# A fused attention and feed-forward block: the first batch's v projections in one piece, its v loads ahead of the stores, slots without loops, and the gate as a hyperbolic tangent

### Which function is being tuned?

```python
# x: (8, 1024, 256) f32; q_w, k_w, v_w: (16, 64, 256); l_w: (256, 1024); W_r, W_k, W_v: (256, 256)
def attn(x):
    q = einsum('bsd,hpd->bhsp', x, q_w) + q_b     # k, v alike
    attn = softmax(einsum('bhqp,bhkp->bhqk', q, k) / sqrt(64), axis=2)   # over the queries
    ctx = einsum('bhqk,bhkp->bqhp', attn, v)
    return ctx.reshape(8, 1024, 1024) @ l_w.T + l_b

def ffn(x):
    x_prev = x shifted by one token, a zero row first
    xr = mu_r * x + (1 - mu_r) * x_prev           # xk alike with mu_k
    r = sigmoid(xr @ W_r)
    return r * (square(relu(xk @ W_k)) @ W_v)

x = x + layernorm(attn(layernorm(x)))
x = x + layernorm(ffn(layernorm(x)))
```

### What does the change do?

Four things change. (1) In the first batch the 12 steps of the two v projections, halved between the third and the fourth side before, are done in one piece in the third side; VectorE adds the bias right behind key tile 8's maxima, into two buffers (`v_out` and `mix`, which nothing else uses then), and the two stores go out one behind the other. (2) The load of the next slot's v is issued at the start of the slot, and not behind the v stores, in the first seven slots of each batch; the eighth, whose next slot needs the tiles just projected, loads behind the stores as before. The two halves of `v_pair` have a semaphore each. (3) The loops over slots are gone: all 64 slots are written out on every engine. (4) The gate is 0.5 + 0.5 tanh(r/2), two activations, where it was 1 / (1 + exp(-r)), two activations and a reciprocal on VectorE. In the first batch the splitting of the next weights (`high_w`, `split_w`) also moves behind the exponentials and scalings of the next slot's second key tile, and so does the wait of TensorE for the low half of xn, to the first side of the next slot.

```diff
         AHEAD:  (w_other_dma, 32), (v_pair_dma, 16)  ->  (w_other_dma, 32), (v_pair_dma[0], 16)
...
         def walk(...):
-            with fori(1, B // 2 - 1) as pair_of_batches:
-                for odd in range(2):
-                    batch(pair_of_batches * 2 + odd, odd)
+            for b in range(2, B - 2):
+                batch(b, b % 2)
             batch(B - 2, 0, xt_last=False)
             first = SLOTS - 8
-            with fori(0, 3) as q:
-                for par in range(2):
-                    slot(Slot(q * 2 + (first + par), B - 1, q * 2 + par, par, 1, pre=False, xt=False))
+            for p in range(6):
+                slot(Slot(first + p, B - 1, p, p % 2, 1, pre=False, xt=False))
...
+        def v_out_tile(s, c):
+            if s.thin and c == V_ORDER[1]:
+                return mix[:, :, :, :].rearrange("p w c t -> p (w c t)")
+            return v_out[:, :]
...
         SyncE, slot(s):
+                early_v = s.more and s.p < PAIRS - 1
                 if s.xt:
                     load_x(s.i + 1)
                 if s.out:
                     load_context(s.i - 8, s.b * 256 + 32, s.i - 7)
+                if early_v and not s.first:
+                    load_v(s.i + 1, 1 - s.par)
                 if s.w:
                     load_w(s.i + 2, (s.p + 2) % PAIRS)
...
+                if s.thin:
+                    move_k(s.i + 1, 1 - s.par, 1)
+                    store_low_context(s.i, s.b, s.p)
...
                 if s.pre:
                     for c in V_ORDER:
-                        store_v(s.i, s.b + 1, s.p, c)
-                if s.qk:
+                        store_v(s.i, s.b + 1, s.p, c, v_out_tile(s, c))
+                if s.qk and not s.thin:
                     move_k(s.i + 1, 1 - s.par, 1)
-                if s.more:
+                if not s.more:
+                    load_tail()
+                elif not s.thin:
+                    store_low_context(s.i, s.b, s.p)
+                if s.more and not early_v:
                     if s.pre:
                         sp.wait_ge(v_out_dma, s.i * 32 + 48)
                         sp.sem_inc(sp_passed, 1)
                     load_v(s.i + 1, 1 - s.par)
-                    store_low_context(s.i, s.b, s.p)
-                else:
-                    load_tail()
...
         GpSimd, slot(s):
-                if s.w:
+                if s.w and not s.thin:
                     split_w(s.i + 2)
...
                 if s.more:
                     scale_v(s.i + 1, other, 0)
                     scale_v(s.i + 1, other, 1)
+                if s.thin:
+                    split_w(s.i + 2)
...
         ScalarE:
-                act.activation(ff[:, :], AT_R, ACT.Exp, scale=-1.0).then_inc(ff_step, 1)
+                act.activation(ff[:, :], AT_R, ACT.Tanh, scale=0.5).then_inc(ff_step, 1)
...
-                act.activation(ff[:, :], ff[:, :], ACT.Copy, bias=1.0).then_inc(ff_step, 1)
+                act.activation(ff[:, :], ff[:, :], ACT.Copy, bias=0.5, scale=0.5).then_inc(ff_step, 1)
...
-                if s.w:
+                if s.w and not s.thin:
                     high_w(s.i + 2)
-                if s.thin:
-                    high_weights(s.p)
                 if s.more:
                     exp_head(s.i + 1, 1, 0)
...
                     exp_head(s.i + 1, 1, 1)
+                if s.thin:
+                    high_w(s.i + 2)
+                    high_weights(s.p)
...
         VectorE:
-            def in_v(i, c):
-                dve.wait_ge(v_done, v_at(i, c))
-                dve.wait_ge(v_out_dma, i * 32 + (V_ORDER.index(c) * 16 + 16))
-                dve.tensor_tensor(v_out[:, :], (AT_V0, AT_V1)[c], v_bias[:, halves(c)],
+            def in_v(s, c):
+                dve.wait_ge(v_done, v_at(s.i, V_ORDER[1] if s.thin else c))
+                dve.wait_ge(v_out_dma, s.i * 32 + (16 if s.thin else V_ORDER.index(c) * 16 + 16))
+                dve.tensor_tensor(v_out_tile(s, c), (AT_V0, AT_V1)[c], v_bias[:, halves(c)],
...
-                dve.reciprocal(ff[:, :], ff[:, :]).then_inc(tail_step, 1)
...
                 max_ahead(s, 8, 0)
                 inverse_ahead(s, 7)
                 max_ahead(s, 8, 1)
+                if s.thin:
+                    in_v(s, V_ORDER[0])
+                    in_v(s, V_ORDER[1])
                 if s.xt:
                     in_norm(s.i + 1)
                 inverse_ahead(s, 8)
                 max_ahead(s, 9, 0)
+                if s.thin:
+                    max_ahead(s, 9, 1)
                 if s.first:
                     dve.wait_ge(wv_rows_dma, 128)
                 keep_low_context(s.i)
-                max_ahead(s, 9, 1)
-                if s.thin:
-                    dve.wait_ge(v_done, v_at(s.i, V_ORDER[1]))
-                    in_v(s.i, V_ORDER[0])
-                    in_v(s.i, V_ORDER[1])
+                if not s.thin:
+                    max_ahead(s, 9, 1)
...
         TensorE:
                 if s.thin:                                  # third side
                     pe.wait_ge(f_done, f_at(s.i + 1, 3))
                     pe.wait_ge(xn_other_dma, s.i * 32 + 32)
-                    project_pair(own_v(0), own_v(1), FIRST_STEPS)
+                    project_pair(own_v(0), own_v(1))
...
             def fourth_side(s):
-                if s.thin:
-                    project_pair(own_v(0), own_v(1), LAST_STEPS)
...
-                if s.xt:
-                    pe.wait_ge(xn_step, xn_at(s.i + 1, "low"))
-                elif s.qk:
-                    pe.wait_ge(f_done, f_at(s.i + 1, 3))
-                else:
-                    pe.wait_ge(tail_step, tail_at(s.i - 11, "product"))
                 if s.ffn:
+                    if s.xt:
+                        pe.wait_ge(xn_step, xn_at(s.i + 1, "low"))
+                    elif s.qk:
+                        pe.wait_ge(f_done, f_at(s.i + 1, 3))
+                    else:
+                        pe.wait_ge(tail_step, tail_at(s.i - 11, "product"))
                     feed_v(s.i - 10, AT_V)
```

More of the change, by code:

```diff
@@ L72, in attention_ffn_block @@
         v_out = sb("v_out", [P, HALF])
+        mix = sb("mix", [P, 2, DC, P])
         v_bias = sb("v_bias", [P, HP])
@@ L83, in attention_ffn_block @@
         y_t = sb("y_t", [P, DC, P + 1])
-        mix = sb("mix", [P, 2, DC, P])
         mix_hi, mix_lo = sb("mix_hi", [P, 2, DC, P], F32R), sb("mix_lo", [P, 2, DC, P], F32R)
@@ L138, in attention_ffn_block @@
         rstd_in, rstd_att, rstd_x1, rstd_ff = sems("rstd_in rstd_att rstd_x1 rstd_ff")
-        x_in_dma, w_raw_dma, x_res_dma, v_pair_dma = sems("x_in_dma w_raw_dma x_res_dma v_pair_dma")
+        x_in_dma, w_raw_dma, x_res_dma = sems("x_in_dma w_raw_dma x_res_dma")
+        v_pair_dma = sems("v_pair_dma0 v_pair_dma1")
         c_in_dma = sem("c_in_dma")
@@ L149, in attention_ffn_block @@
             "t_att t_att_power t_att_norm t_x1 t_x1_power t_y t_mix t_mix_high")
-        t_relu, t_square, t_ka_high, t_exp, t_gate, t_ff, t_ff_power, t_ff_norm, t_out = sems(
-            "t_relu t_square t_ka_high t_exp t_gate t_ff t_ff_power t_ff_norm t_out")
+        t_relu, t_square, t_ka_high, t_gate_step, t_ff, t_ff_power, t_ff_norm, t_out = sems(
+            "t_relu t_square t_ka_high t_gate_step t_ff t_ff_power t_ff_norm t_out")
         IN = "stats mean norm".split()
@@ L158, in attention_ffn_block @@
         MIX = "diff mix high".split()
-        TAIL = "square high gate product stats mean norm out".split()
-        FF = "relu exp sum".split()
+        TAIL = "square high product stats mean norm out".split()
+        FF = "relu tanh gate".split()
         AHEAD = {
@@ L167, in attention_ffn_block @@
             "sp": ((xt_dma, 32), (v_out_dma, 16), (c_out_dma, 32), (out_dma, 16),
-                   (w_other_dma, 32), (v_pair_dma, 16)),
+                   (w_other_dma, 32), (v_pair_dma[0], 16)),
         }
@@ L208, in attention_ffn_block @@
         V_ORDER = (1, 0)
-        FIRST_STEPS, LAST_STEPS = range(3 * DC), range(3 * DC, 6 * DC)
         OUT, OUT_LAST = (None, range(4), range(4, PAIRS)), (range(3), range(3, 5), range(5, PAIRS))
@@ L230, in __init__ @@
             def __init__(self, i, b, p, par, odd, depth=4, pre=True, xt=True, w=True, qk=True, more=True):
-                last = isinstance(p, int) and p == 7
+                last = p == 7
                 self.i, self.b, self.p, self.par = i, b, p, par
@@ L237, in __init__, with walk @@
                 self.thin, self.after_thin = depth == 0, depth == 1
-                self.first = isinstance(i, int) and i == 0
+                self.first = i == 0
                 self.pre, self.xt, self.w, self.qk, self.more = pre, xt, w, qk, more
                 self.out, self.post, self.ffn, self.fin = (depth >= d for d in (1, 2, 3, 4))
-        def walk(fori, first_tiles, slot, tail):
+        def walk(first_tiles, slot, tail):
             def batch(b, odd, depth=4, xt_last=True):
@@ L413, in load_w, with store_v @@
```

(67 more changed lines are left out.)

### What does the profiler show before the change?

One profiled execution on the slowest core, in us unless ns is written; L12 is line 12 of the kernel. 1 busy time (PEld: TensorE's weight loads), 2 busy tenths in 40 slices (PEclk: granted clock), 3 DMA queues, 4 the chain that ended last, 5 costly groups with the idle time before them and its releaser, 6 DMA issues.

```text
span 2869.2 us, 56969 instructions
## 1 busy us (share of the span) xinstructions
PE 2701.1 (94%) x18056; PEld 1688.3 (59%) x18056; DVE 2131.5 (74%) x3442; ACT 1734.3 (60%) x3055; POOL 936.8 (33%) x1481
## 2 busy tenths in 40 slices
PE   7878788999999999999999999999999999999976
PEld 5434344666666666666666666666666666555556
DVE  5545545787888788888878887888888887777767
ACT  3545555666666666666656666666666666666632
POOL 2212122333333333333333333333333333333334
PEclk9888889999999999999999999999999999999987
DMA  8343344555545554555455455545654555344430
GB/s 215 82 124 82 97 108 127 143 155 163 150 134 152 161 148 133 157 161 150 132 159 154 125 154 163 146 132 156 163 151 129 156 161 154 95 128 127 119 125 19
DMA packets 409536, 393.95 MB, mean 137 GB/s; under 512 B 38944, under 2 KB 365984, under 8 KB 409248
## 3 DMA queue, kind: packets, MB, share of 16 engines
q1 hardware_dynamic: 335248, 350.11, 45.0%
q10 hardware_dynamic: 74000, 40.33, 4.7%
HBM read 140.39 MB, written 108.00 MB: 87 GB/s over the span
## 4 chain that ended last, share of the span: by engine, by line
PE 85%; DVE 5%; DMA 4%; issue 3%; POOL 1%; ACT 1%; SPq 0%; DVEq 0%; POOLq 0%; ACTq 0%
PE context L1430 32%; PE score L1420 25%; PE side L1397 17%; PE side L1366 6%; PE context L1366 5%; DMA v_scr<-v_out 2%; DVE neg_max L1055 1%; DMA v_pair<-v_scr 1%; PE side L1372 1%; DMA v_scr<-e_ring 1%; DVE c_out L1014 1%; DVE v_out L1050 0%; PE context L1445 0%; ACT c_out L864 0%; ACT e_ring L826 0%
## 5 line engine op out<-in xcount | busy, mean ns | idle before, releaser
L826 ACT ACTIVATE e_ring<-score,neg_max 128x1024 f32<-128x1024 f32 x1024 | 1138.0, 1113 | 856.2 <-DVE neg_max L1055 845.8
L1055 DVE TENSOR_REDUCE neg_max<-score 128x1 f32<-128x1024 f32 x1024 | 1219.7, 1213 | 411.6 <-PE score L1420 411.0
L1430 PE MATMUL context<-e_ring,v_scaled 128*64 128x512 f32 x4096 | 957.0, 609 | 38.3 <-POOL v_scaled L648 38.2
L1420 PE MATMUL score<-q,k_own 64*128 64x512 f32 x3072 | 842.6, 406 | 54.5 <-DVE xn L1014 30.0
L1420 PE MATMUL score<-q,k_moved 64*128 64x512 f32 x3072 | 841.0, 406 | 1.6
L1420 PEld LDWEIGHTS score<-q,k_own 64*128 64x128 f32 x3072 | 546.8, 187 | 314.6 <-ACT e_ring L826 207.4
L1430 PEld LDWEIGHTS context<-e_ring,v_scaled 128*64 128x64 f32 x4096 | 276.0, 139 | 587.2 <-issue 525.9
L1420 PEld LDWEIGHTS score<-q,k_moved 64*128 64x128 f32 x3072 | 546.9, 187 | 73.6 <-ACT e_ring L826 10.4
L648 POOL TENSOR_TENSOR v_scaled<-v_pair,e_inv 128x128 f32<-128x128 f32 x512 | 202.4, 401 | 1063.8 <-DVE e_inv L1059 953.6
L1397 PE MATMUL side<-xt,w 64*128 64x512 f32 x3024 | 502.5, 387 | 0.0
L1397 PEld LDWEIGHTS side<-xt,w 64*128 64x128 f32 x3024 | 391.3, 184 | 58.6
(11 more groups left out here) (212 smaller groups left out, 3090.5 us busy)
## 6 DMA issues: line engine op xcount, KB each, us to landing
k_moved<-k_own SPq DMA_DIRECT2D x256, 256.0 KB, 3.7
w<-w SPq DMA_DIRECT2D x126, 320.0 KB, 5.9
c_scr<-c_out ACTq DMA_DIRECT2D x63, 512.0 KB, 5.9
v_pair<-v_scr SPq DMA_DIRECT2D x63, 512.0 KB, 5.3
c_low_scr<-c_out SPq DMA_DIRECT2D x63, 512.0 KB, 5.5
v_scr<-v_out SPq DMA_DIRECT2D x112, 256.0 KB, 2.3
c_in<-c_scr SPq DMA_DIRECT2D x56, 512.0 KB, 4.0
c_in<-c_low_scr SPq DMA_DIRECT2D x56, 512.0 KB, 5.0
```

Of the source, the lines that this page charges most:

```text
L826: act.activation(e_ring[:, (2 * kt + h) % (2 * E_KEYS), :], score[h][:, :], ACT.Exp, bias=neg_max[:, kt % 2, h:h + 1], accum_out=e_sum[:, ...
L1055: dve.reduce_max(neg_max[:, kt % 2, h:h + 1], score[h][:, :], AX.X, negate=True).then_inc(max_done, 1)
L1420: mm = pe.matmul(score[h][:, halves(c)], k[rows, kp, keys], q_tile(qp, par, c)[rows, :], start=term == 0, stop=term == 2)
L1430: mm = pe.matmul(context[head_rows(h), halves(c)], v_scaled[:, kt % E_KEYS, head_rows(h)], e_ring[:, (2 * kt + h) % (2 * E_KEYS), halves(c ...
```

### How fast was the old version?

| what | before |
|---|---|
| median of three runs | 2875.95 us |
| the profiled execution, and its span | 2871.19 us, span 2869.2 us |
| busy: PE, DVE, ACT, POOL | 2701.1, 2131.5, 1734.3, 936.8 us |
| stretch 2460 to 2720 us (last batch): PE busy | 247.32 us of 260 |
| stretch 2720 to 2869 us (tail): PE, DVE, ACT busy; granted clock | 107.75, 105.89, 43.10 us of 149; 0.81 |
| v_pair<-v_scr, a load of 512 KB, issue to landing | 5.3 us, x63 |
| w<-w, a move of 320 KB, issue to landing | 5.9 us, x126 |
| VectorE's reciprocal of the gate, line 1117, 128x256 | 1753 ns |
| maximum of a head (line 1055); exponential of a head (line 826) | 1213 ns; 1113 ns |
| PE score L1420 waited for "issue", 1000 to 2460 us | 5.0 us, once |

### What was expected?

TensorE was taken to bound from the second batch on, each slot's end chain in the first. Savings of 77 and 6 us (83) there, 7 us for loop turns and 5 us in the tail gave 95 us less: 2781 us, range 2748 to 2818.

### Faster or slower?

The kernel now needs 2.9% less time.

The kernel after takes 2790.03 us (median of 4 runs, 2789.31 to 2791.57), the kernel before 2874.45 us (2871.53 to 2877.73): 84.4 us less, a ratio of 0.9707 with a 95% interval of 0.969 to 0.9724. The profiled executions show 80.3 us of it, in spans of 2869.2 and 2788.9 us; what follows goes by those two.

What follows compares the result with a forecast made beforehand.

Steps and rivals of the forecast that it cites:

- 11 us less in each of seven slots, 77 us: First batch, slot ends: with stores and v load off the chain, a slot falls from 51 to about 40 us.
- 11 us of chain: First batch, slot end: without stores and load, what is left is through by about 196 us, 11 us less.
- 3 us of clock: First batch: the next slot's first context, 6.64 us at a low clock against 3.58 later, gains 3 us more.
- 3 us of lateness: First batch: the weights, split and moved later, should reach the next slot's first side some 3 us late.
- About 3 us a slot of this sum lost again, since the weights are split later: First batch: 1.55 us of GpSimd and a 5.9 us move begin later, reaching the first side some 3 us late.
- 6 us at the eighth slot of the first batch: End of the first batch: about 6 us less at the eighth slot, though its load stays behind the stores.
- 7 us for the turns of both loops: Loop turns: 5.0 us for TensorE's one wait, plus a few more in the last batch's short loop, 7 us less.
- The "few more" us of the short loop: Last batch: the short loop's turns were said to cost a few us beyond the 5.0 us wait, within 7 us.
- 5 us in the tail for ten reciprocals: Tail, VectorE busy 105.89 of 149 us: ten reciprocals of 1753 ns go, partly on the chain, 5 us less.
- Nothing in the full slots: From the second batch on: TensorE bounds, so one reciprocal less on VectorE or an earlier load gives nothing.
- the rival of 2901 us: 48 full slots: early 512 KB loads delay moves 2.5 us each, 120 us, giving 2901 us; chance of slower 0.04.
- the 95 us: Whole kernel: the forecast's summed saving, 95 us less, giving 2781 us.

### Why the forecast came close, and which of its steps failed

The forecast was 2781 us, with a range of 2748 to 2818; measured were 2790.03 us. The main cause is the end of the first batch's slots. There the kernel before did in a row: half of the v projections, an addition, a store, a second addition through the same buffer, a second store and the load of v, and only then the next slot's first context, at half the clock (6.64 us where it takes 3.58 at full clock). The change takes the stores and the load off this chain. The steps from one context copy to the next fell from 50.73 to 39.40 us in the mean of the first six, and all eight steps from 403.6 to 325.8 us: 77.8 us of the 80.3 us between the two profiled executions. With none of this, only the slots written out and the new gate, they sum to 403.3 us and the kernel takes 2858.97 us; with only the load put back behind the stores, and SyncE's order around it, it takes 2809.31 us, with the projections halved again and through one buffer 2824.3 us. By the same eight steps the one piece with its two buffers, without the early load, takes off 58.5 us, the early load without the one piece 42.8 us, and both 77.5 us. Neither is "the" cause: they shorten one chain. The 58.5 us also hold a different order of SyncE's transfers and a later split of the weights, which no run took out of it.

- *11 us less in each of seven slots, 77 us.* Right in size: the steps into slots 1 to 7 fell by 75.7 us (354.35 to 278.70). The mechanism was right in the main: stores and load are off the chain. Two parts of it were too large and met each other. The 11 us of chain and 3 us of clock less 3 us of lateness were the forecast's 11; with the weights' split and move early as well (below) a slot took 37.69 us, so that, by that kernel, the first two are 13.0 us together and not 14, and the lateness is 1.7 us and not 3. And the next slot's first context was at full clock in four of seven slots only (3.65 us); in three the granted clock fell and it took 4.79 to 5.29 us. Two of these three steps are no longer than the others, as TensorE then stands less for the move of w; the third, the step into slot 7, took 42.28 us. That the net came out at 11.3 us a slot is in part luck.
- *About 3 us a slot of this sum lost again, since the weights are split later.* Right about the chain, too large in size, and the later split is only one of two things that hold the move. In the kernel after, the split of w (until 214.29 us of a slot) and then its move are what the first side waits for, 3.6 us of standing in all. But with the split put back early the kernel took 9.4 us longer (2799.41 us): SyncE, which issues the transfers, issued the move behind the low context's store and two v stores all the same, it landed at the same distance, and TensorE, sooner at the spot, idled 2.2 us and went on at a granted clock of 0.50 in four of six slots. With the move of w put ahead of those stores as well it took 2782.22 us, and the six steps 37.69 us in the mean. So two things held the move, the split and, right behind it, the order on SyncE's queue; together they cost 1.7 us a slot at most, as VectorE's maxima also start sooner in that kernel. The Trainium skill, "DMA: Bandwidth & Descriptors", section "Anatomy of one DMA — SWDGE (gpsimd) path", says that a semaphore wait happens on the issuing sequencer before dispatch. The trace of the early split agrees for SyncE: it issued nothing from 208.02 to 212.44 us, waiting for the low context, and the move at 214.85 us behind three stores, though the move's data were ready at 212.06 us.
- *6 us at the eighth slot of the first batch.* This step failed: 2.1 us (49.21 to 47.09). The wait for the first store is gone, but SyncE issues both v stores behind the low context's, a line of the diff that the sum left out: the first goes out at 372.22 us, though the additions ended at 366.6. Of the two stores the slower takes 3.9 us; the load behind them takes 3.3 us and the context runs at a low clock, 5.38 us. With SyncE's order in the first batch as before the change, the v stores ahead of the low context's, the same step took 42.39 us, 6.8 less than before.
- *7 us for the turns of both loops.* The turn of the long loop alone is worth 6.7 us (47.77 to 41.04 us with only loops and gate changed): 5.0 us of standing and slower scores behind it (2.93 us in place of 1.58). The "few more" us of the short loop don't exist; its steps were 41.0 us before.
- *5 us in the tail for ten reciprocals.* 2.2 us, and 1.6 us with only loops and gate changed. VectorE's busy time in the last 149 us fell from 105.9 to 88.5 us, but the chain there goes on through mixing, splitting and the projections. Tanh itself cost nothing: 384 ns for a 128x256 gate in both kernels. The Trainium skill, "ScalarE: Activation LUTs", section "Table sets: the hidden batching unit", lists tanh in exp's set; the trace agrees: the kernel after, with exponentials and tanh by turns, shows one table load of 1283 ns, as the kernel before does.
- *Nothing in the full slots, and no hold-up of the moves there (the rival of 2901 us).* Right for the load and the reciprocal: a full slot takes 41.03 us in the kernel after and 41.04 us before. The feared hold-up of the weights' moves by early loads isn't there. Missed was the same line of the diff, the load of each batch's eighth slot now standing behind the low context's store: 7.0 us of load and a context at a low clock at slot 16. Put ahead of that store, the load made the five such steps 8.6 us shorter and the kernel took 2784.43 us. The sum put this term at nothing.

The account of the 95 us, by the two profiled executions: 80.3 us came. Missing are 8.2 us of this last term (the steps into slots 16, 24, 32, 40 and 48, the loop's turn taken off), 3.9 us at the first batch's eighth slot, 2.8 us in the tail and 1.3 us in the first seven slots; small differences in the other direction make up the rest. By the medians 84.4 us came, so that part of the closeness to 2781 us is the scatter of the executions.

Left open: which part of the one piece's 58.5 us is the second buffer's, which the place of the additions and which the two other differences named above, as no run parted them; what decides whether the granted clock falls behind a wait; and why the medians of loops and gate alone differ by 14.8 us where the profiled executions differ by 12.4, though the kernel before scatters over 6 us.

### What carries over to other kernels?

When a chain of waits runs through buffer, store and load, ask for each link what it costs with the others gone: here two remedies of 42.8 and 58.5 us were worth 77.5 us together. A queue's order is part of the dependence: before moving an engine's work ahead, look what the issuing engine waits for in front of the transfer, for the same early split lost 7.7 us in the first batch with the move behind three stores and won 8.3 us with it ahead of them. The order of two transfers also decided the eighth slots: the low context's store ahead of the v stores or the v load cost 4.7 us once and 8.6 us in five later steps. And price a wait of TensorE with the work behind it: in the slots where the granted clock fell to 0.50, 24 matmuls took 4.6 us in place of 3.0.

### What did the runs show of the hardware that was not expected?

Work done sooner made the kernel slower. With the weights split early, TensorE was ready sooner for a transfer that landed at the same distance, idled 2.2 us in one piece, and the granted clock of the next stretch was 0.50 (the lower level, 1.2 GHz): 4.61 us for 24 matmuls that took 3.03 us in the kernel after. The length of the gap alone does not tell when this happens. In the same kernel a gap of 2.34 us was followed by a stretch at 1.00. In the kernel after, gaps of 1.50 and 0.17 us in one slot were followed by 0.50 from 173 to 175 us and a context of 5.29 us, and gaps of the same length in the next slot by full clock and 3.65 us. What tells the two apart is open.

VectorE's small subtraction for the feed-forward weights (128x256) became four times as long in the kernel after, where it starts while GpSimd splits w (the timeline of the kernel after: start, us, engine, operation, operands):

```profile
212.55 1.73 POOL L627 TENSOR_TENSOR w<-w_raw,w 128x640 fp32r<-128x640 f32 x1
212.80 1.76 DVE L1028 TENSOR_TENSOR ffn_lo<-ff,ffn_hi 128x256 fp32r<-128x256 f32 x1
```

It took about 420 ns in the kernel before, and 620 to 626 ns with the weights split early, where a scaling of 0.40 us on GpSimd begins 0.06 us ahead of it. In the kernel after the two end within 0.3 us of each other, and VectorE's next maxima start late by it: 7.7 us behind the context's copy, and 6.0 us with the weights split early. That the two engines share something is inferred from these times only.
